# Graph attention followed by routed experts: routed slots counted singly, the last gates on VectorE, statistics and sums moved

### What does this kernel compute?

```python
def gat_layer(x, adj, W, a_self, a_neigh, b):          # 512 x 128, then 512 x 512
    feat = einsum('nf,hfo->hno', x, W)
    e = leaky_relu((feat*a_self).sum(-1)[:, :, None] + (feat*a_neigh).sum(-1)[:, None, :], 0.2)
    alpha = softmax(e - 1e10 * (1.0 - adj), axis=-1)
    return elu(concat_heads(einsum('hnm,hmo->hno', alpha, feat) + b))
...
x = x + gat_layer(gat_layer(ctx, layernorm(x), *w0), layernorm(x), *w1)
xt = layernorm(x).reshape(2048, 512)
cw = combine_weights(xt, gate_w)                        # 4 of 16 experts per token
out = sum_e cw[:, e:e+1] * (swiglu(xt @ up[e].T) @ down[e].T)
x = x + out + swiglu(xt @ shared_up.T) @ shared_down.T
```

### Which lines change?

Four things change. (1) On every engine each routed slot beyond the 64th has its own check for use. TensorE leaves its loop two slots early and takes the last two down-products after it, without further up-products; VectorE weighs the last slot after its loop. (2) The gates of the last three shared steps, and the low parts of the last four (and of the step before them), are made by VectorE, which reads the up-product where TensorE left it. (3) The sum of weight products, before two reductions of 128x2048, becomes eight of 128x512. (4) The statistics of graphs 2 and 3 move from unit 0 to unit 1, with the inverse root by Newton steps, and graph 2's mask moves to the start of unit 2.

```diff
+        LAST_GATES = SS - 3
...
-                for g, a in ((1, 25), (2, R + 8), (3, 3 * R + 8)):
+                for g, a in ((1, 25), (2, 2 * R), (3, 3 * R + 8)):
                     if 0 <= r - a < NC + 2:
                         make_mask(g, r - a)
...
             def shared_step(s):
-                shared_gate(s)
-                if s >= 1:
+                if s < LAST_GATES:
+                    shared_gate(s)
+                if 1 <= s < LAST_GATES:
                     shared_hidden_low(s - 1)
...
             with pool.Fori(ALWAYS // 4, PAIRS // 2) as q:
-                for h in range(2):
-                    in_use = pool.value_load(ctl[0:1, 1, bass.ds(4 * q + 2 * h, 1)], min_val=0, max_val=1)
+                for j in range(4):
+                    in_use = pool.value_load(ctl[0:1, 1, bass.ds(4 * q + j, 1)], min_val=0, max_val=1)
                     with pool.If(in_use):
-                        slot_pair(q, h)
+                        slot(q, j)
...
-            def sum_products(n):
+            def sum_product(i):
...
+                k, n = i // 2, i % 2
+                dve.wait_ge(products_ready, i + 1)
+                nc.vector.tensor_reduce(out=wa[:, 1 + k, n * H:(n + 1) * H], in_=w1_products[:, n, k, :].rearrange("p (h o) -> p h o", h=H),
                                         op=ALU.add, axis=AX.X, negate=True).then_inc(wa1_ready, 1)
...
-                if 8 <= r < 8 + TT - NC:
+                if 8 <= r < 8 + NC:
                     last = statistics(r - 4)
...
+                if R + 2 <= r < R + 2 + 2 * NC:
+                    last = statistics(r - R - 2 + 2 * NC)
...
+                if 0 <= r - R - 12 < 8 and r % 2 == 0:
+                    later_deviation((r - R - 12) // 2)
+                if 16 <= r < 16 + 2 * KC:
+                    sum_product(r - 16)
...
+            def last_gate(s):
+
+                dve.wait_ge(silu_done, s + 1)
+                dve.wait_ge(hid_turned, s)
+                nc.vector.tensor_tensor(hid[:], sg[:], up_bank(s, 1), ALU.mult).then_inc(hid_ready, 1)
...
+            for s in range(LAST_GATES, SS - 1):
+                last_gate(s)
+                last_hidden_low(s - 1)
             split_low(0, 0, PARTS * SH)
+            last_gate(SS - 1)
+            last_hidden_low(SS - 2)
             split_low(0, 1, PARTS * SH)
             x_low(0, 0)
+            last_hidden_low(SS - 1)
             split_low(0, 2, PARTS * SH)
...
+            r = dve.value_load(before_last[0:1, 0:1], min_val=ALWAYS - 2, max_val=RS - 2)
+            dve.wait_ge(down_done, SS + r + 2)
+            dve.wait_ge(added, 16 * r)
+            nc.vector.tensor_scalar(y_sb[:, bass.ds((r + 1) % 2, 1), :].rearrange("p a n -> p (a n)"), f_ps[:, 2, :],
+                                    w_tab[:, bass.ds(r + 1, 1)], None, ALU.mult).then_inc(y_ready, 1)
...
+            with pe.Fori(ALWAYS // 4 - 1, PAIRS // 2 - 1) as q:
+                for j in range(2, 6):
+                    in_use = pe.value_load(ctl[0:1, 1, bass.ds(4 * q + j + 2, 1)], min_val=0, max_val=1)
                     with pe.If(in_use):
-                        slot_pair(q, h)
+                        slot(q, j)
+            r = pe.value_load(before_last[0:1, 0:1], min_val=ALWAYS - 2, max_val=RS - 2)
+            experts_left = [expert_of(r), expert_of(r + 1)]
+            routed_down(r, experts_left[0])
+            turn_hidden(SS + r + 1)
+            routed_down(r + 1, experts_left[1])
```

More of the change, by code:

```diff
@@ L202, in gat_then_experts @@
         used = sb("used", [1, 1], i32)
+        before_last_f = sb("before_last_f", [1, 1])
+        before_last = sb("before_last", [1, 1], i32)
         landed = sb("landed", [1, GATHERS], i32)
@@ L535, in make_mask @@
                 if i == 0 and g == 2:
-                    pool.wait_ge(wa1_ready, 2)
+                    pool.wait_ge(wa1_ready, 2 * KC)
+                    pool.wait_ge(inverse_ready, 2)
                 if i == 0 and g == 3:
@@ L643, in _ @@
                         gather(b, b, b + 1, -1)
-            shared_hidden_low(SS - 1)
             gather(GATHERS, 0, GATHERS + 1, 1)
@@ L649, in _, with slot @@
                 pool.wait_ge(tile_out[i], 16 * (TT // 2))
[L652 to L656, removed]
-            for h in range(2):
-                slot_pair(0, h, first=True)
+            def slot(q, j, first=False):
+                r = 4 * q + j
+                gather(r + AHEAD_G, (j + AHEAD_G) % GATHERS, 2 * r + 6, r + 2)
+                scatter(r, j % 2, 2 * r + 7, first=first and j == 0)
+            for j in range(4):
+                slot(0, j, first=True)
             with pool.Fori(1, ALWAYS // 4) as q:
-                for h in range(2):
-                    slot_pair(q, h)
+                for j in range(4):
+                    slot(q, j)
             with pool.Fori(ALWAYS // 4, PAIRS // 2) as q:
-                for h in range(2):
-                    in_use = pool.value_load(ctl[0:1, 1, bass.ds(4 * q + 2 * h, 1)], min_val=0, max_val=1)
+                for j in range(4):
+                    in_use = pool.value_load(ctl[0:1, 1, bass.ds(4 * q + j, 1)], min_val=0, max_val=1)
                     with pool.If(in_use):
-                        slot_pair(q, h)
+                        slot(q, j)
             for b in range(GATHERS):
@@ L671, in _ @@
                 pool.sem_inc(pool_waited, 1)
-            scattered = pool.value_load(used[0:1, 0:1], min_val=ALWAYS, max_val=2 * PAIRS)
+            scattered = pool.value_load(used[0:1, 0:1], min_val=ALWAYS, max_val=RS)
             pool.wait_ge(added, 16 * scattered)
@@ L831, in _ @@
                     second_split(0)
-                if r == 22:
+                if r == 18:
                     act.wait_ge(var_done, 2)
-                    nc.scalar.activation(rstd[:, NC:TT], rstd[:, NC:TT], ACT.Sqrt).then_inc(std_done, 1)
+                    nc.scalar.activation(rstd[:, NC:2 * NC], rstd[:, NC:2 * NC], ACT.Sqrt).then_inc(std_done, 1)
             def split_high(i, p, unit):
@@ L859, in shared_silu @@
                     act.wait_ge(hid_ready, s)
-                nc.scalar.activation(sg[:], up_bank(s, 0), ACT.Silu)
-                nc.scalar.activation(up_sb, up_bank(s, 1), ACT.Copy).then_inc(silu_done, 1)
+                last = nc.scalar.activation(sg[:], up_bank(s, 0), ACT.Silu)
+                if s < LAST_GATES:
+                    last = nc.scalar.activation(up_sb, up_bank(s, 1), ACT.Copy)
+                last.then_inc(silu_done, 1)
             def shared_hidden(s):
@@ L930, in _ @@
             slot(0, 0)
-            with act.Fori(0, ALWAYS // 2) as j:
+            with act.Fori(0, ALWAYS // 2 - 1) as j:
                 slot(2 * j + 1, 1)
                 slot(2 * j + 2, 0)
+            slot(ALWAYS - 1, 1)
             with act.Fori(ALWAYS // 2, PAIRS) as j:
[L935 to L938, removed]
+                for i in range(2):
+                    in_use = act.value_load(ctl[0:1, 1, bass.ds(2 * j + i, 1)], min_val=0, max_val=1)
+                    with act.If(in_use):
+                        slot(2 * j + i, i)
         @block.vector
@@ L1032, in elu_step @@
                 nc.vector.scalar_tensor_tensor(out_, below_zero, -1.0, values[p % 2], ALU.add, ALU.max).then_inc(elu_done, 1)
-            def sum_products(n):
-                if n == 0:
-                    dve.wait_ge(products_ready, 2 * KC)
-                nc.vector.tensor_reduce(out=wa[:, 1:1 + KC, n * H:(n + 1) * H], in_=w1_products[:, n, :, :].rearrange("p k (h o) -> p k h o", h=H),
+            def sum_product(i):
+                k, n = i // 2, i % 2
+                dve.wait_ge(products_ready, i + 1)
+                nc.vector.tensor_reduce(out=wa[:, 1 + k, n * H:(n + 1) * H], in_=w1_products[:, n, k, :].rearrange("p (h o) -> p h o", h=H),
                                         op=ALU.add, axis=AX.X, negate=True).then_inc(wa1_ready, 1)
@@ L1056, in normal_statistics, with newton_first, newton_round, later_deviation @@
                     then(last)
+            def newton_first(a, b):
+                v, y, bits = newton[:, 0, a:b], rstd[:, a:b], newton[:, 1, a:b].bitcast(i32)
+                then(nc.vector.tensor_scalar(v, mv[:, a:b, 1], EPS, None, ALU.add))
+                then(nc.vector.tensor_scalar(bits, v.bitcast(i32), 1, None, ALU.logical_shift_right))
+                then(nc.vector.tensor_scalar(y.bitcast(i32), bits, -1.0, float(0x5f3759df), ALU.mult, ALU.add))
+            def newton_round(a, b):
+                v, y, w = newton[:, 0, a:b], rstd[:, a:b], newton[:, 1, a:b]
+                then(nc.vector.scalar_tensor_tensor(w, y, -0.5, y, ALU.mult, ALU.mult))
+                then(nc.vector.tensor_tensor(w, w, v, ALU.mult))
+                then(nc.vector.scalar_tensor_tensor(y, w, 1.5, y, ALU.add, ALU.mult))
+            def later_deviation(n):
+                a, b = 2 * NC, TT
+                if n == 0:
+                    for t in range(a, b):
```

(86 more changed lines are left out.)

### What did one profiled run look like?

The page is one execution under the profiler, slowest core; times in us unless marked ns, Lnnn a source line. Parts: engine busy times, 40 slices in busy tenths (PEclk is TensorE's granted clock), DMA queues, the critical chain, the costliest instruction groups (busy, mean ns, idle before and its releaser), DMA issues.

```text
span 1235.3 us, 26120 instructions
## 1 busy us (share of the span) xinstructions
PE 1182.8 (96%) x7801; PEld 1086.5 (88%) x7802; DVE 800.9 (65%) x1688; ACT 578.3 (47%) x1310; POOL 663.2 (54%) x793
## 2 busy tenths in 40 slices
PE   4989999999999998999999989999999999999996
PEld 1978999898999998999998889999999999999896
DVE  5889799987988778308979254443555545454642
ACT  2567677576757677334333343322333333342431
POOL 3776567555555656245544645454555555555552
PEclk9989999998999989899999999999999999999998
DMA  6311121311221241611111264554665656665543
GB/s 199 107 38 44 35 63 53 97 51 36 70 74 39 67 182 44 213 18 21 24 18 18 48 200 96 140 146 79 147 150 140 157 140 157 146 151 145 144 77 59
DMA packets 50685, 118.35 MB, mean 96 GB/s; under 512 B 10800, under 2 KB 11824, under 8 KB 50608
## 3 DMA queue, kind: packets, MB, share of 16 engines
q0 software_dynamic: 18832, 43.26, 19.1%
q1 hardware_dynamic: 31776, 74.10, 17.8%
HBM read 85.23 MB, written 32.11 MB: 95 GB/s over the span
## 4 chain that ended last, share of the span: by engine, by line
PE 75%; DVE 11%; issue 5%; POOL 2%; ACT 2%; DMA 2%; DVEq 1%; ACTq 0%; SPq 0%; POOLq 0%
PE o_ps L1407 13%; PE o_ps L1588 8%; PE o_ps L1589 8%; PE o_ps L1590 8%; PE tr_ps L1392 7%; PE f_ps L1603 5%; PE f_ps L1605 5%; PE f_ps L1604 5%; DVE attention L1009 3%; PE f_ps L1613 2%; PE tr_ps L1575 2%; PE tr_ps L1588 1%; PE tr_ps L1589 1%; PE tr_ps L1590 1%; DMA out_rows<-t_sb,sidx 1%
## 5 line engine op out<-in xcount | busy, mean ns | idle before, releaser
L483 POOL TENSOR_SCALAR attention<-attention,mx 128x512 f32<-128x512 f32 x256 | 189.1, 742 | 170.1 <-DVE mx L1009 168.0
L1588 PE MATMUL o_ps<-split,xT_hi 128*128 (+1 forms) x720 | 241.8, 336 | 3.8 <-DVE xT_lo L1318 3.1
L1589 PE MATMUL o_ps<-split,xT_hi 128*128 (+1 forms) x720 | 233.8, 325 | 0.0
L1590 PE MATMUL o_ps<-split,xT_lo 128*128 (+1 forms) x720 | 232.6, 323 | 0.0
L631 POOL DMA_INDIRECT out_rows<-t_sb,sidx x72 | 121.1, 1682 | 168.7 <-DVE t_sb L1332 101.7
L694 ACT ACTIVATE attention<-tr_ps 128x512 f32<-128x512 f32 x256 | 153.1, 601 | 121.6 <-PE tr_ps L1392 119.9
L998 DVE SCALAR_TENSOR_TENSOR f_ps<-f_ps,scol,t_sb 128x512 f32<-128x512 f32 x256 | 180.7, 752 | 11.7 <-ACT f_ps L687 7.1
L1392 PE MATMUL tr_ps<-ident,attention 128*128 128x128 f32 x1024 | 163.4, 284 | 11.5 <-POOL attention L483 10.7
L1314 DVE TENSOR_TENSOR hid<-sg,o_ps 128x352 f32<-128x352 f32 x73 | 38.0, 520 | 188.1 <-ACT sg L845 187.7
L1407 PEld LDWEIGHTS o_ps<-feat_even,attention 128*128 128x128 f32 x1024 | 135.3, 203 | 11.5 <-issue 9.7
L1588 PEld LDWEIGHTS o_ps<-split,xT_hi 128*128 128x128 f32 x720 | 135.9, 189 | 7.7 <-issue 6.8
(11 more groups left out here) (251 smaller groups left out, 2204.6 us busy)
## 6 DMA issues: line engine op xcount, KB each, us to landing
w_stage<-in_experts SPq DMA_DIRECT2D x36, 704.0 KB, 5.6
t_sb<-t_rows SPq DMA_DIRECT2D x64, 256.0 KB, 3.2
w_stage<-in_experts SPq DMA_DIRECT2D x18, 768.0 KB, 6.6
x_sb<-in_x SPq DMA_DIRECT2D x4, 1024.0 KB, 7.0
out_rows<-x_sb SPq DMA_DIRECT2D x4, 1024.0 KB, 5.8
xn_rows<-x_sb SPq DMA_DIRECT2D x4, 1024.0 KB, 4.7
out_rows<-t_sb POOLq DMA_DIRECT2D x16, 256.0 KB, 4.0
out_rows<-t_sb,sidx POOLq DMA_INDIRECT x72, 4.8
```

The lines of the kernel that those rows point to most:

```text
L483: nc.gpsimd.tensor_scalar(ring[:, r % RING, :], ring[:, r % RING, :], -1.0, mx[:, r % RING:r % RING + 1], ALU.mult, ALU.add).then_inc(shif ...
L1588: nc.tensor.matmul(bank, xT_hi[:, i, k, :], hi, start=(k == 0), stop=False)
L1589: nc.tensor.matmul(bank, xT_hi[:, i, k, :], lo, start=False, stop=False)
L1590: last = nc.tensor.matmul(bank, xT_lo[:, i, k, :], hi, start=False, stop=(k == KC - 1))
```

### How fast was the old version?

| what | before |
|---|---|
| median of three runs | 1237.05 us (1235.32 to 1238.05) |
| the profiled execution | 1236.98 us, span 1235.3 us |
| TensorE, VectorE, ScalarE, GpSimd busy | 96%, 65%, 47%, 54% of the span |
| 48 to 110 us (most of unit 0): TensorE, VectorE busy; mean granted clock | 55.24 us, 57.62 us; 0.94 |
| 110 to 180 us: TensorE, VectorE busy; clock | 70.00 us, 59.16 us; 1.00 |
| 700 to 720 us (end of the shared steps): TensorE busy; clock | 16.15 us; 0.91 |
| 720 to 1224 us (routed slots): TensorE busy; clock | 499.63 us; 1.00 |
| 1224 us to the end: TensorE busy | 1.46 us |
| scatters of routed results | 72, median 4.8 us from issue to landing |

### What was predicted before the run?

TensorE was taken to bound shared steps and routed slots, VectorE nearly full in unit 0. Gains of 2, 3 and about 1 us made 6 us with an even count, 13 us odd; forecast 1229 us, range 1221 to 1236.

### Did it help?

Slower: a run takes 1.1% more time than it did.

The change makes the kernel slower: 1252.08 us (1250.39 to 1255.47, four runs) against 1236.18 us before (four runs), a ratio of 1.0114 with a 95% interval of 1.0088 to 1.0140. The profiled execution took 1255.47 us with a span of 1252.6 us, 17.3 us longer than the span before.

What follows compares the result with a forecast made beforehand.

Steps and rivals of the forecast that it cites:

- The up-product and the turn that leave the ending: End of the routed slots: the last down-product no longer stands behind an up-product (3.95 us) and a turn, about 4.3 us together.
- the hidden values waited for in their place: End of the routed slots: TensorE waits instead for the hidden values of the last slot, a cost of 1.5 us or so.
- More checks for use are passed on TensorE before the last two down-products: End of the routed slots: extra checks on TensorE cost about 1.5 us, leaving a gain of about 1 us there.
- the sentence on the way to slower: Each skipped check costs about 1 us on TensorE, again on GpSimd after the last scatter; about 1240 us, slower 0.09.
- An odd count saves a slot of 6.7 us: Routed slots: with an odd count a whole slot of 6.7 us disappears; held somewhat less likely than even.
- End of the shared steps, gain 3 us: TensorE's 2.96 us wait for GpSimd shortens by some 1.6 us; a 0.9 us wait and part of the low clock go.
- Unit 0 and unit 1, net gain 2 us: Short reductions remove TensorE's 2.49 us wait and low clock, about 4 us; statistics moved to unit 1 give back about 2 us.

### Why was the prediction wrong?

The prediction said 1229 us, in a range of 1221 to 1236 us, and gave "slower" a chance of 0.09. The kernel took 1252.08 us, 1236.18 us before.

The main cause of the loss is the ending of the routed slots. Each slot that isn't used costs a check on every engine, and the change makes each engine pass nine of them one by one. TensorE passes its nine ahead of its last two down-products: 10.74 us of idle time. VectorE reaches its own nine only when it has split the hidden values of the last slot, which wait for TensorE's last but one down-product, and passes them ahead of the last weighing: 10.78 us of idle time, 8.0 us of them after the last down-product had ended. Before, the last weighing and the last down-products stood inside the conditional slots, and the skipped checks came after them. That part of the change alone, put into the kernel before, took it from 1239.39 to 1253.53 us, and its trace is longer from VectorE's weighing of the 69th slot on only (49.0 us to the end, 34.3 us before). With the checks nested, so that three are skipped on TensorE, VectorE and GpSimd in place of nine, the changed kernel took 1237.39 us, beside 1239.39 us for the kernel before.

Term by term:

- **The up-product and the turn that leave the ending (about 4.3 us forecast), and the hidden values waited for in their place (about 1.5 us).** Right in size: the down-products now follow each other with a wait of 1.64 us between them. The up-product that was read (1220.91 to 1224.86 us) already stood behind the last down-product, off the path; the one ahead of it, from 1214.19 to 1218.14 us, is as long, so the sum isn't changed by that.
- **"More checks for use are passed on TensorE before the last two down-products, about 1.5 us."** This step failed. The check was named, and put on the right engine and in the right place, but its price was a guess that no row supported. In the trace before, skipped checks cost nothing to see: on TensorE and VectorE they came after the last useful work. Measured, a skipped check costs TensorE 1.1 us (10.74 us with nine, 4.10 us with three).
- **VectorE's checks.** Missing from the sum: 10.78 us of idle time ahead of the last weighing. The diff puts the last weighing behind VectorE's loop, as it puts the last down-products behind TensorE's; the prediction saw only the second. VectorE's control instructions take about 2.3 us for two checks and the turn of the loop. This comes on top of TensorE's: with the nested checks on TensorE alone, the one execution that was traced needed 42.4 us from the weighing of the 69th slot to its end, 49.5 us in the changed kernel, and VectorE still stood for 10.88 us (the times of that kernel, 1246.67 to 1255.75 us, spread too widely to show the gain).
- **The low clock behind TensorE's idle time.** Missing. From the first matmul of the down-product that follows to its weighing 4.5 us passed, with the granted clock at 0.51; before, at the full clock, 2.6 us (1205.07 to 1207.67 us).
- **GpSimd's tail.** Named only in the sentence on the way to slower. From the last weighing to the end of the span it grew from 14.2 to 17.7 us, for nine skipped checks in place of four, 0.7 us each.
- **An odd count saves a slot of 6.7 us.** The count was odd, which the prediction held the less likely, and the size was right: 71 scatters, and one slot period of 6.73 us is gone. It was not enough. From the weighing of the 69th slot to the end the balance is +12.9 us up to the next weighing (idle time and low clock), +5.5 us up to the last one (VectorE's checks less the up-product), -6.7 us for the slot, +3.5 us in the tail: 15.2 us, which is the difference between 49.5 and 34.3 us.
- **End of the shared steps, gain 3 us.** Right and a little small: 3.1 us between two marks of TensorE's timeline and 0.9 us one step before them.
- **Unit 0 and unit 1, net gain 2 us.** Wrong in sign in the profiled executions. The wait of 2.49 us went, but a stretch at the low clock stayed and grew (0.81 from 64 to 80 us before, 0.58 from 80 to 96 us after), and TensorE waits longer for VectorE at the start of unit 1. The first turn of gathered rows came at 711.50 and 709.99 us in the two profiled kernels with the old attention units, and at 714.79 to 720.22 us in the four with the new ones. In the median times the loss must be smaller, since the changed kernel with the pairs of slots put back, which holds everything but the ending, gained about 2 us (1237.47 against 1239.39 us). Which of the moved pieces makes it, the statistics, the sums or the mask, was not tried and stays open.

The sentence on the strongest way to slower had the mechanism, a skipped check of about 1 us on TensorE and again on GpSimd. It ended at 1240 us: VectorE's checks and the low clock aren't in it. Its chance was far too small for a price that no row bounded.

### What carries over to other kernels?

Ask of every run-time check not what it costs while it is taken, hidden behind queued work, but what stands behind the checks that are skipped. Work that is moved out of a conditional loop to its end waits for all of them, on every engine that does so, and where the engines depend on each other in that place the waits add up. Check for a group first and for the single case inside it, so that the number of skipped checks stays small. And set what is saved against what is still skipped: with three skipped checks left per engine, this kernel's ending was only 2.4 us shorter than before, although a slot of 6.7 us had gone.

### What did the hardware show?

- A skipped check, a value loaded into a register and a branch, costs 1.1 us on TensorE (6.64 us for six), about as much on VectorE (6.25 us for six with two turns of the loop; 2.3 us for two with one), and 0.7 us on GpSimd (4.3 us for six). In the checked slots that are in use no such time shows: they follow each other every 6.74 us (1196.37 to 1203.11 us), before every 6.72 us (1194.23 to 1200.95 us).
- The profile gives TensorE's time in these checks no instruction of its own: it stands as "issue", idle time that ends by nothing. The Trainium skill, "Perfetto Trace Analysis", section Sequencer Loop, says that the sequencer puts engine instructions into a queue but carries out control instructions itself; by that rule a queue of matmuls hides a check until it runs dry. The trace agrees: no gap in the used slots, 10.74 us where no matmul was left.
- 10.7 us without a matmul brought the granted clock down to its lower level, and the next down-product ran on it from its first to its last matmul (0.51). With the nested checks on TensorE alone, 4.11 us without a matmul did so too (0.50 from 1211.0 to 1213.8 us).
- The profile's releaser can be wrong where an engine's own control instructions fill its idle time: with the nested checks on three engines, a weighing that began at 1226.33 us was put down to a scatter that landed at 1226.8 us.
